# Mixing stage: GpSimd's squares, weighted branches and the last normalisation on ScalarE

**Profile.** One profiled execution on the slowest core, in us unless ns is written; L12 is line 12 of the kernel. 1 busy time (PEld: TensorE's weight loads), 2 busy tenths in 40 slices (PEclk: granted clock), 3 DMA queues, 4 the chain that ended last, 5 costly groups with the idle time before them and its releaser, 6 DMA issues. The chain is left out here.

```text
span 2219.5 us, 30469 instructions
## 1 busy us (share of the span) xinstructions
PE 1766.6 (80%) x9645; PEld 1340.2 (60%) x9646; DVE 1513.3 (68%) x4487; ACT 728.9 (33%) x1393; POOL 566.0 (26%) x438
## 2 busy tenths in 40 slices
PE   5898543999899656878367799999998855899997
PEld 3566443998888523444224366456645545799996
DVE  5766497778888358898586688788776424355655
ACT  4444492333332122222122233533352221223332
POOL 1222102343444135534100212121212200122221
PEclk9776655788877667777666698889887875799998
DMA  6533333212212120000030000000000031556562
GB/s 177 155 105 94 125 142 126 48 39 52 46 39 44 56 76 29 29 29 19 10 109 1 1 2 10 11 2 10 10 10 0 10 117 59 184 192 202 185 202 60
DMA packets 188407, 156.44 MB, mean 70 GB/s; under 512 B 109873, under 2 KB 165364, under 8 KB 186906
## 3 DMA queue, kind: packets, MB, share of 16 engines
q1 hardware_dynamic: 180762, 133.27, 20.3%
q0 software_dynamic: 7552, 22.03, 3.3%
HBM read 123.28 MB, written 41.42 MB: 74 GB/s over the span
## 5 line engine op out<-in xcount | busy, mean ns | idle before, releaser
L2259 ACT ACTIVATE expert_hT<-expert_h_bank,expert_b1s 128x128 f32<-128x128 f32 x320 | 91.4, 369 | 193.0 <-PE expert_h_bank L2231 193.0
L2231 PE MATMUL expert_h_bank<-expert_xT,expert_w1s 128*128 128x128 f32 x1280 | 152.5, 278 | 0.0
L2231 PEld LDWEIGHTS expert_h_bank<-expert_xT,expert_w1s 128*128 128x128 f32 x1280 | 148.3, 194 | 1.1
L2243 PE MATMUL expert_o_bank<-cross_w_all,expert_hT 128*128 x640 | 144.6, 379 | 0.0
L1558 PE MATMUL dec_r_bank<-dec_xfT,dec_w 128*128 128x512 f32 x256 | 129.6, 670 | 5.5 <-ACT dec_xfT L1700 5.5
L2243 PEld LDWEIGHTS expert_o_bank<-cross_w_all,expert_hT 128*128 128x128 f32 x640 | 118.6, 190 | 14.5
L1537 PE MATMUL dec_r_bank<-dec_vwb,dec_aT 65*128 65x512 f32 x128 | 110.5, 1055 | 20.9 <-ACT dec_aT L1680 20.9
L1581 PE MATMUL dec_o_bank<-dec_w,dec_hid 128*128 128x256 f32 x512 | 111.9, 379 | 0.8 <-ACT dec_hid L1706 0.8
L348 DVE SCALAR_TENSOR_TENSOR qkv_conv<-qkv_pre,qkv_taps,qkv_conv 128x512 f32<-128x512 f32 x144 | 96.3, 740 | 15.1 <-ACT qkv_conv L307 15.0
L1581 PEld LDWEIGHTS dec_o_bank<-dec_w,dec_hid 128*128 128x128 f32 x512 | 97.2, 190 | 14.8 <-ACT dec_hid L1706 1.6
L250 PE MATMUL qkv_mm_bank<-qkv_xt,qkv_w 128*128 128x512 f32 x192 | 94.9, 654 | 13.0 <-DMA qkv_xt<-in_x_T 11.7
(11 more groups left out here) (446 smaller groups left out, 4385.3 us busy)
## 6 DMA issues: line engine op xcount, KB each, us to landing
expert_w1s<-in_L_ffn_W SPq DMA_DIRECT2D x40, 1024.0 KB, 5.5
toeplitz<-in_fir_pad SPq DMA_DIRECT2D x8, 1024.0 KB, 12.7
qk_T<-qkv_act POOLq DMA_DIRECT2D x32, 256.0 KB, 5.1
long_toep<-toeplitz SPq DMA_DIRECT2D x8, 1024.0 KB, 4.8
delta_kq<-qk_T SPq DMA_DIRECT2D x32, 256.0 KB, 3.3
cross_w_all<-in_L_ffn_W SPq DMA_DIRECT2D x8, 1024.0 KB, 10.7
expert_b2s<-in_L_ffn_b SPq DMA_DIRECT2D x40, 128.0 KB, 2.9
qkv_xt<-in_x_T SPq DMA_DIRECT2D x8, 512.0 KB, 4.7
```

Of the source, the lines that this page charges most:

```text
L2231: mm = nc.tensor.matmul(hb[par][i][:, m * P:(m + 1) * P], w1s[:, slot, k, f:f + P], xT[:, par, k], start=(k == 0), stop=(k == KD - 1))
L2243: mm = nc.tensor.matmul(ob[par][:, 0:D], hT[:, par, k], w2f[:, bass.ds(e * (HT * D) + k * D, D)], start=(k == 0), stop=(k == HT - 1))
L2259: ins = nc.scalar.activation(hT[:, par, f], hb[par][i][:, m * P:(m + 1) * P], ACT.Gelu, bias=b1s[:, slot, f:f + 1])
```

**Old kernel.**

- time before, median of 3 runs: 2219.74 us (2207.99 to 2228.75)
- the profiled execution: 2221.19 us, span 2219.5 us
- busy: PE / DVE / ACT / POOL: 1766.6 / 1513.3 / 728.9 / 566.0 us
- instructions: PE / DVE / ACT / POOL: 9645 / 4487 / 1393 / 438
- squares on GpSimd, first and last start: 770.0 and 1021.8 us

**Computes.**

```python
def branch_stats(x):
    m = x.mean(-1)
    s = jnp.sqrt(jnp.maximum(x.var(-1), 1e-06))
    return jnp.concatenate([m, s], -1)
...
gate_in = jnp.concatenate([x, branch_stats(fir_short), branch_stats(fir_long), branch_stats(delta_out), branch_stats(v)], -1)
logits = jax.nn.gelu(gate_in @ mlp_w1 + mlp_b1, approximate=False) @ mlp_w2 + mlp_b2
temp = jax.nn.softplus(gate_log_temp) + 0.0001
logits = logits.reshape(b, l, NH, 4) / temp[None, None, :, None]
w = jax.nn.softmax(logits, -1)
o = w[..., 0:1] * fir_short + w[..., 1:2] * fir_long + w[..., 2:3] * delta_out + w[..., 3:4] * v
o = o * jax.lax.rsqrt(jnp.mean(o * o, -1, keepdims=True) + 1e-05) * o_norm_w
return o.reshape(b, l, NH * DV) @ Wo
...
x = _layernorm(x + attention(x))
```

**Modification.** GpSimd has no program in the stage any more. ScalarE makes the squares (three buffers in place of two) and, one operation for each chunk and head with the weight as its scale, the products of two branches; VectorE adds them one after the other. The square of the mixed heads goes from VectorE to ScalarE, and its sum is taken after the statistics. The last normalisation is a ScalarE operation with scale and bias; VectorE makes the bias.

```diff
--- before.py
+++ after.py
@@ -1028,7 +1028,7 @@
         eps = sc.sb("eps", [P, 1])
         xt = sc.sb("xt", [P, 2, KD, S])
         xtok = sc.sb("xtok", [P, 2, NC, D])
-        sq = sc.sb("sq", [P, 2, NC, NH, HD])
+        sq = sc.sb("sq", [P, 3, NC, NH, HD])
         sums = sc.sb("sums", [P, 2, NC, NB, NH])
         m2 = sc.sb("m2", [P, NC, NB, NH])
         var = sc.sb("var", [P, NC, NB, NH])
@@ -1038,7 +1038,7 @@
         lg = sc.sb("lg", [P, NC, NH, NB])
         wts = sc.sb("wts", [P, NC, NH, NB])
         top = sc.sb("top", [P, NC, NH])
-        part = sc.sb("part", [P, 2, NC, NH, HD])
+        part = sc.sb("part", [P, 1, NC, NH, HD])
         pp = sc.sb("pp", [P, 2, NC, NH, HD])
         o = sc.sb("o", [P, 2, NC, NH, HD])
         osq = sc.sb("osq", [P, NC, NH])
@@ -1047,7 +1047,7 @@
         mv = sc.sb("mv", [P, 2, NC])
         mtmp = sc.sb("mtmp", [P, 4, NC])
         rstd = sc.sb("rstd", [P, NC])
-        rstd2 = sc.sb("rstd2", [P, NC])
+        rstd2, nb = sc.sb("rstd2", [P, NC]), sc.sb("nb", [P, NC])
         st_b = sc.ps("st")
         hid_b = [sc.ps(f"hid{i}") for i in range(2)]
         lg_b = sc.ps("lg")
@@ -1062,7 +1062,8 @@
         st_done, st_out = sc.sem("stats_turned"), sc.sem("stats_copied")
         hid_done, gelu_done, lg_done = sc.sem("hidden_done"), sc.sem("gelu_done"), sc.sem("logits_done")
         sm_step, lg_ready, exp_done, w_done = sc.sem("softmax_step"), sc.sem("logits_ready"), sc.sem("exp_done"), sc.sem("weights_done")
-        p_step, p_done, mix_step, o_mixed = sc.sem("pool_step"), sc.sem("pool_part_done"), sc.sem("mix_step"), sc.sem("o_mixed")
+        p_done, mix_step, o_mixed = sc.sem("parts_done"), sc.sem("mix_step"), sc.sem("o_mixed")
+        osq_done, nb_done = sc.sem("o_squared"), sc.sem("scale_done")
         n_step, o_var, o_root, o_done = sc.sem("norm_step"), sc.sem("o_var"), sc.sem("o_root"), sc.sem("o_done")
         oT_done, oT_out, wo_done = sc.sem("o_turned"), sc.sem("o_turned_copied"), sc.sem("wo_done")
         y_done, ln_step, ln_var, ln_root, x1_done = sc.sem("y_done"), sc.sem("ln_step"), sc.sem("ln_var"), sc.sem("ln_root"), sc.sem("x1_done")
@@ -1105,7 +1106,7 @@
                     sp.dma_start(xt[:, par], x_T[:, :, bass.ds(u * S, S)]).then_inc(x_in[par], 16)
 
                 def load_tok(u, par, n):
-                    at_least(sp, ln_step, u * 5 - 5)
+                    at_least(sp, x1_done, u - 1)
                     sp.dma_start(xtok[:, par], x_tok[:, bass.ds(u, 1)].rearrange("p b c e -> p (b c) e")).then_inc(xr_in[par], 16)
 
                 pipeline(sp, B, [(0, load), (2, load_tok)])
@@ -1163,6 +1164,27 @@
                 act.wait_ge(set_step, 4)
                 nc.scalar.activation(temp[:, 4], temp[:, 3], ACT.Ln).then_inc(act_set, 1)
 
+                def squares(u, par, n):
+                    if isinstance(u, int) and u < 2:
+                        act.wait_ge(fs_in[u], NC * 16)
+                    for j in range(NB):
+                        at_least(act, sq_read, u * NB + j // 3)
+                        nc.scalar.activation(sq[:, j % 3].rearrange("p c h e -> p c (h e)"), seq(branches[j], u), ACT.Square).then_inc(sq_done, 1)
+
+                def parts(u, par, n):
+                    act.wait_ge(w_done, u + 1)
+                    at_least(act, o_var, u)
+                    for j in range(2):
+                        src = seq_heads(branches[j], u)
+                        for c in range(NC):
+                            for h in range(NH):
+                                ins = nc.scalar.activation(pp[:, j, c, h], src[:, c * 1, h], ACT.Copy, scale=wts[:, c, h, j:j + 1])
+                        ins.then_inc(p_done, 1)
+
+                def square_o(u, par, n):
+                    act.wait_ge(o_mixed, u + 1)
+                    nc.scalar.activation(flat(pp[:, 0]), flat(o[:, par]), ACT.Square).then_inc(osq_done, 1)
+
                 def exp(u, par, n):
                     act.wait_ge(lg_ready, u + 1)
                     nc.scalar.activation(wts[:], lg[:], ACT.Exp).then_inc(exp_done, 1)
@@ -1195,8 +1217,13 @@
                 def project(u, par, n):
                     act.wait_ge(ln_var, u + 1)
                     nc.scalar.activation(rstd[:], mv[:, 1], ACT.Sqrt, bias=eps[:, 0:1]).then_inc(ln_root, 1)
-
-                pipeline(act, B, [(2, exp), (1, mlp), (2, root_o), (3, turn_o), (0, stats), (3, project)])
+                    act.wait_ge(nb_done, u + 1)
+                    dst = seq(do_all, u)
+                    for c in range(NC):
+                        ins = nc.scalar.activation(dst[:, c], xtok[:, par, c], ACT.Identity, scale=rstd2[:, c:c + 1], bias=nb[:, c:c + 1])
+                    ins.then_inc(x1_done, 1)
+
+                pipeline(act, B, [(2, exp), (2, parts), (0, squares), (1, mlp), (2, square_o), (2, root_o), (3, turn_o), (0, stats), (3, project)])
 
             @block.vector
             def _(dve):
@@ -1224,7 +1251,7 @@
                     for j in range(NB):
                         nc.vector.tensor_reduce(sums[:, 0, :, j], seq_heads(branches[j], u), AX.X, ALU.add)
                         dve.wait_ge(sq_done, u * NB + (j + 1))
-                        ins = nc.vector.tensor_reduce(sums[:, 1, :, j], sq[:, j % 2], AX.X, ALU.add)
+                        ins = nc.vector.tensor_reduce(sums[:, 1, :, j], sq[:, j % 3], AX.X, ALU.add)
                         ins.then_inc(sq_read, 1)
                     dve.wait_ge(sq_read, u * NB + NB)
                     mean = stat[:, :, :, 0]
@@ -1252,26 +1279,27 @@
                     at_least(dve, oT_done, u * KD - KD)
                     for c in range(NC):
                         nc.vector.tensor_tensor(o[:, par, c], seq_heads(branches[2], u)[:, c], per_head(wts[:, c, :, 2], HD), ALU.mult)
-                        ins = nc.vector.tensor_tensor(part[:, 1, c], seq_heads(branches[3], u)[:, c], per_head(wts[:, c, :, 3], HD), ALU.mult)
+                        ins = nc.vector.tensor_tensor(part[:, 0, c], seq_heads(branches[3], u)[:, c], per_head(wts[:, c, :, 3], HD), ALU.mult)
                     ch(ins)
                     of = flat(o[:, par])
-                    ch(nc.vector.tensor_tensor(of, of, flat(part[:, 1]), ALU.add))
-                    dve.wait_ge(p_done, u + 1)
-                    nc.vector.tensor_tensor(of, of, flat(pp[:, 0]), ALU.add).then_inc(o_mixed, 1)
-                    dve.wait_ge(o_mixed, u + 1)
-                    ch(nc.vector.tensor_tensor(flat(part[:, 0]), of, of, ALU.mult))
-                    nc.vector.tensor_reduce(osq[:], part[:, 0], AX.X, ALU.add).then_inc(o_var, 1)
+                    ch(nc.vector.tensor_tensor(of, of, flat(part[:, 0]), ALU.add))
+                    dve.wait_ge(p_done, u * 2 + 1)
+                    ch(nc.vector.tensor_tensor(of, of, flat(pp[:, 0]), ALU.add))
+                    dve.wait_ge(p_done, u * 2 + 2)
+                    nc.vector.tensor_tensor(of, of, flat(pp[:, 1]), ALU.add).then_inc(o_mixed, 1)
 
                 def norm(u, par, n):
                     ch = Chain(dve, n_step, u)
                     of = flat(o[:, par])
+                    dve.wait_ge(osq_done, u + 1)
+                    nc.vector.tensor_reduce(osq[:], pp[:, 0], AX.X, ALU.add).then_inc(o_var, 1)
                     dve.wait_ge(o_root, u + 1)
                     ch(nc.vector.reciprocal(osq[:], top[:]))
                     nc.vector.tensor_tensor(of, of, per_head(osq[:].rearrange("p c h -> p (c h)"), HD), ALU.mult).then_inc(o_done, 1)
                     dve.wait_ge(o_done, u + 1)
 
                 def project(u, par, n):
-                    ch = Chain(dve, ln_step, u * 5)
+                    ch = Chain(dve, ln_step, u * 4)
                     y = xtok[:, par]
                     dve.wait_ge(wo_done, u + 1)
                     dve.wait_ge(xr_in[par], n * 16 + 16)
@@ -1285,34 +1313,9 @@
                     moments(dve, nc, ch, bn, mv, mtmp, D).then_inc(ln_var, 1)
                     dve.wait_ge(ln_root, u + 1)
                     ch(nc.vector.reciprocal(rstd2[:], rstd[:]))
-                    for c in range(NC):
-                        ins = nc.vector.tensor_scalar(seq(do_all, u)[:, c], y[:, c], mv[:, 0, c:c + 1], rstd2[:, c:c + 1],
-                                                      ALU.subtract, ALU.mult)
-                    ch(ins)
+                    nc.vector.scalar_tensor_tensor(out=nb[:], in0=mv[:, 0], scalar=-1.0, in1=rstd2[:], op0=ALU.mult, op1=ALU.mult).then_inc(nb_done, 1)
 
                 pipeline(dve, B, [(2, soft), (0, stats), (2, norm), (3, project)])
-
-            @block.gpsimd
-            def _(pool):
-                def squares(u, par, n):
-                    if isinstance(u, int) and u < 2:
-                        pool.wait_ge(fs_in[u], NC * 16)
-                    for j in range(NB):
-                        at_least(pool, sq_read, u * NB + (j - 1))
-                        nc.gpsimd.tensor_tensor(sq[:, j % 2].rearrange("p c h e -> p c (h e)"), seq(branches[j], u), seq(branches[j], u),
```

(13 more changed lines are left out.)

**Forecast.** VectorE bounds the old turn at 36.14 us; the ring, lengthened to 44.1 us, replaces it: 8 us more a turn, +48 us over six turns, about 13 us back at the ends, net +35: 2254 us, range 2230 to 2282.

**Effect.** New time over old: 1.0285, so slower.

The changed kernel takes 2286.14 us (median of 4 runs, 2273.43 to 2290.75) against 2221.86 us before (4 runs on the same chips): the ratio is 1.0285, 95% interval 1.0235 to 1.0336. It is slower, by more than the forecast of 2254 us and above its range of 2230 to 2282 us.

A forecast was written before the change was run, and what follows sets the result against it.

The forecast's parts named there:

- the ring: Mixing stage: softmax, Gelu, logits, projection, residual, next softmax; 31.55 us a turn, forecast to become 44.1 and replace VectorE as limit.
- 4.59 us of slack: Mixing stage, each turn: the projection ends at 952.09 us and VectorE uses it only at 956.68.
- the products and squares queued ahead of Gelu: ScalarE's queue, each turn: 32 products put at 7 us and four squares at 4 us, all delaying Gelu.
- The relief of VectorE: Mixing stage: less waiting for GpSimd (2.3 us) and faster operations beside it; VectorE alone would need some 27 us a turn.
- the credit for the ends: Turns at both ends of the stage, without Gelu behind the new work or losing slow GpSimd squares: give back about 13 us.
- the size of the turn: Full turns of the mixing stage: 44.1 us, 8 us more a turn; six turns hold nearly all of it, +48 us.
- the normalisation's move: Last normalisation goes from VectorE to ScalarE ahead of the next exponential: net 0.8 us more a turn.
- the chain of the prediction: Mixing stage, softmax to next softmax through all engines: 31.55 + 7 + 4 + 0.8 + 0.8 = 44.1 us a turn.

**Why the prediction was wrong.**

**The main cause of the measured outcome** is the place of the new operations in ScalarE's queue. ScalarE took its operations in the order written, and Gelu was placed behind 32 products and 4 squares: in one turn TensorE had its input ready at 937.75 us, and Gelu started at 953.36. Gelu is one link of a ring through all engines (softmax, Gelu, logits, projection, residual, next softmax), so the ring replaced VectorE as the limit: in the middle of the stage a turn took 45.5 to 49.6 us where it had taken 36.0 to 36.8. With exactly the same operations on ScalarE, but the products between the Gelus, the squares behind them and two copies ahead of a square root, the kernel took 1.0064 of the time before (interval 1.0038 to 1.0089), against 1.0285 (1.0235 to 1.0336) in the order of the change. So the order, not the amount of work, made about three quarters of the loss; the cause of the last quarter is not shown.

**The direction and the ring were right.** The prediction said that the ring has 4.59 us of slack in a turn, that the products and squares queued ahead of Gelu lengthen it by more than that, and that it then replaces VectorE as the limit; it did. The relief of VectorE also came, and was worth nothing in that order: its busy time in the stage fell from 255.2 to 198.9 us, and it waited 75.5 us for the projection instead, 16.1 us before. Multiplications of 256 columns took 0.42 us, with GpSimd at work beside them 0.84. The Trainium skill's page "GPSIMD Engine Reference", section "1. Specifications", says that GpSimd shares its SBUF interfaces with VectorE and that they contend when a VectorE instruction has two SBUF inputs. The trace agrees: 0.42 against 0.84 us.

**Two steps of the sum failed, by about the same amount**: the credit for the ends of the stage, by 14.4 us, and the size of the turn, by 16.8 us over all turns.

**The credit for the ends** had the wrong sign. The prediction held that the turns at both ends, which have no Gelu behind the new work or lose GpSimd's slow squares, give back about 13 us; it named no row for this. They cost 1.4 us. The first softmax came only 1.6 us closer to the stage's start, as VectorE had not waited for the squares there. It waited for the load of the gate's temperature, and one multiplication ran long beside a square of GpSimd (797.66 to 799.56). The kernel before:

```profile
784.98 0.06 DVE L1205 MEMSET mix_eps<- 128x1 f32 x1 [26.93 <-DMA mix_temp<-in_L_attn_gate_log_temp]
...
797.85 1.80 DVE L1232 TENSOR_TENSOR mix_m<-mix_stat 128x64 f32<-128x64 f32 x1
```

The changed kernel has the same wait for the load, 26.90 us, and the multiplication is short:

```profile
786.30 0.23 DVE L1259 TENSOR_TENSOR mix_m<-mix_stat 128x64 f32<-128x64 f32 x1
```

The end of the stage got 3.0 us longer. With no Gelu behind it, the new work was still no faster there than GpSimd's: the square root of the last mixed heads started 15.5 us after the last softmax before (1083.00 - 1067.51) and 16.1 us after it with the change (1135.34 - 1119.28). More is lost at TensorE's last projection, of the kernel before:

```profile
1096.15 5.41 PE L1153 MATMUL mix_wo_bank<-mix_wo,mix_oT 128*128 128x256 f32 x16 [4.24 <-ACT mix_oT L1184]
```

and of the changed kernel:

```profile
1149.91 5.82 PE L1154 MATMUL mix_wo_bank<-mix_wo,mix_oT 128*128 128x256 f32 x16 [6.75 <-ACT mix_oT L1206]
```

It waits for ScalarE's copies, 2.5 us longer, and these now stand behind four normalisations of the sequence ahead (2.07 us for the four).

**The size of the turn**: the ring was put at 44.1 us, and the five full turns have a mean of 47.6 us. In one of 48.30 us, softmax to Gelu took 18.32 us, 15.7 more than before. The prediction had added 12.6 us to the ring, with the normalisation's move as a net 0.8; as that move takes 1.4 us from VectorE at the other end of the ring, this means 14.0 between softmax and Gelu. The products took 7.65 us, not 7, and the squares 4.79 us, not 4, of which 0.78 was a wait for a free buffer. By the Trainium skill's page "ScalarE: Activation LUTs", section "What ACT_TABLE_LOAD costs", an operation takes 186 ns and 0.833 ns for each column, 93 ns more for each per-partition scale or bias, and neighbours overlap by 93 ns. The trace agrees: as an estimate that gives 332 ns for 64 columns with a scale, 1039 ns for 1024 columns and 585 ns for 256 columns with both, and it shows 333, 1041 and 588; sixteen products took 3.92 us.

The rest of this miss lies between the first Gelu and the end of the projection, taken as unchanged at 23.13 us. The windows of that stretch show the granted TensorE clock in the column behind POOL. The kernel before:

```profile
928.96:952.09 23.13, 20.29 (x68) 13.23 (x68) 20.72 (x18) 5.20 (x8) 17.42 (x13) 0.70 0.11 36
```

two turns of the changed kernel:

```profile
907.89:930.62 22.73, 20.52 (x70) 13.90 (x71) 8.08 (x12) 6.51 (x10) 0.00 (x0) 0.69 0.08 24
953.36:978.84 25.48, 23.27 (x70) 14.71 (x71) 8.09 (x12) 6.52 (x10) 0.00 (x0) 0.61 0.07 21
```

and the kernel with the products between the Gelus and the copies ahead of the root:

```profile
943.03:968.78 25.75, 23.49 (x70) 14.65 (x71) 18.61 (x26) 17.91 (x46) 0.00 (x0) 0.60 0.09 27
```

At a granted clock of 0.61 instead of 0.69 the stretch is 2.75 us longer, and TensorE's busy time in it grows by as much for the same 70 multiplications (20.52 to 23.27). In sum: the turns cost 64.8 us where 48 were forecast, and the ends 1.4 where -13 were: 66.2 against 35, in the profiled execution.

**What the chain of the prediction did not see** came out when only the products and their addition went back to GpSimd: the kernel took 2279.01 us (ratio 1.0315), no better than the change. Three of the four squares were done at once, and the fourth waited 11.11 us for a buffer that VectorE frees after the mixing, with Gelu behind it. With that square moved behind the Gelus as well, it took 2219.62 us (1.0045). So a price list of operations ahead of Gelu was not enough: a queue passes on the waits of what stands in it, too. With the squares alone back on GpSimd it took 2249.81 us (1.0183), and TensorE still waited 11.68 us a turn for Gelu, now behind the products alone. With the products between the Gelus it took 2249.15 us (1.0163), and the next limit was a queue of the same kind: TensorE waited 5.47 us for two copies behind a square root that waited 5.74 us for VectorE.

What stays open: the low clock. It does not follow the idle time of TensorE alone, since the order with the copies ahead of the root has it too, with 3.10 us of idle time where the change had 16.35. No run set it apart. In the whole stage TensorE's busy time for the same 672 multiplications grew from 227.0 to 232.5 us, so by estimate about 5.5 of the 66 us come from it.

**What to carry to other kernels.**

Before work goes to an idle engine, find what stands behind it in that engine's queue and whether a ring of the pipeline passes through that instruction; the new work costs its time there beyond the ring's slack (4.6 us a turn here), however idle the engine is. Price also what the moved operation waits for (a buffer, another engine), because everything behind it in the queue inherits that wait. When such a change loses, reorder the queue before undoing the change, and put the new work where the engine waits anyway. And name the row of the profile for every gain that is credited: faster squares gave back almost nothing where no engine had waited for them.

**What the hardware showed.**

TensorE's granted clock differed between turns of one execution: in one turn of the changed kernel, four 128x512 matmuls took 1.98 us at the higher level (2.4 GHz, granted clock 1.00 from 934.72 to 936.63 us) and 3.78 us at the lower (1.2 GHz, 0.50 from 954.10 to 957.80), and the same stretch took 22.73 us in one turn and 25.48 in another. ScalarE ran products of 64 columns, each with a scale per partition, at 0.24 us each back to back (16 in 3.92 us), while one square of 1024 columns took 1.04 us: sixteen pieces cost 3.8 times one operation of as many columns.
